# Counts left uncleared, a quarter of the Taylor heads in the count build, two-pass attention, and expert loads begun three stages earlier

**Profile.** One profiled execution on the slowest core, in us unless ns is written; L12 is line 12 of the kernel. 1 busy time (PEld: TensorE's weight loads), 2 busy tenths in 40 slices (PEclk: granted clock), 3 DMA queues, 4 the chain that ended last, 5 costly groups with the idle time before them and its releaser, 6 DMA issues. The chain is left out here.

```text
span 1114.3 us, 14837 instructions
## 1 busy us (share of the span) xinstructions
PE 930.6 (84%) x5519; PEld 599.1 (54%) x5519; DVE 481.3 (43%) x1247; ACT 245.0 (22%) x508; POOL 213.5 (19%) x221
## 2 busy tenths in 40 slices
PE   0577799999999988998889988987668985799990
PEld 0244465566556874576545544555335664477770
DVE  8879500231302123312167667775664324322231
ACT  0356421122110002310212232222214332111110
POOL 4300000000100001000177777770000000211103
PEclk9998899999999996999679999999666556799995
DMA  6300000001000012002133333330007871111102
GB/s 185 110 1 1 1 1 1 1 19 39 20 1 1 29 48 76 1 1 47 40 105 105 107 105 104 105 101 16 0 1 183 206 194 44 38 34 34 29 20 80
DMA packets 37725, 62.23 MB, mean 56 GB/s; under 512 B 6618, under 2 KB 26638, under 8 KB 37494
## 3 DMA queue, kind: packets, MB, share of 16 engines
q1 hardware_dynamic: 28291, 36.63, 11.9%
q0 software_dynamic: 8976, 24.52, 7.9%
q10 hardware_dynamic: 384, 0.07, 0.0%
HBM read 57.06 MB, written 4.15 MB: 55 GB/s over the span
## 5 line engine op out<-in xcount | busy, mean ns | idle before, releaser
L1378 POOL DMA_INDIRECT ee_got<-table,src_idx x160 | 153.4, 959 | 49.6 <-issue 47.7
L895 DVE COPY rl_sums<-rl_sum 128x375 f32<-128x375 f32 (+1 forms) x64 | 31.0, 484 | 208.8 <-PE rl_sum L785 208.8
L821 PE MATMUL rl_acc<-wide_weights,rl_sums 128*125 128x256 f32 x320 | 82.9, 390 | 1.0 <-issue 1.0
L619 ACT ACTIVATE ta_w<-ta_score,taylor_a 125x313 f32<-125x313 f32 (+1 forms) x80 | 37.3, 518 | 164.7 <-PE ta_score L595 164.7
L1170 PE MATMUL la_bank<-edge_units,m 128*128 128x512 f32 (+1 forms) x108 | 63.0, 666 | 12.6 <-ACT edge_units L1176 7.4
L785 PE MATMUL rl_sum<-counts,xs 125*128 125x375 bf16 (+1 forms) x480 | 72.1, 303 | 0.0
L532 PE MATMUL ce_ps<-ce_keys,ce_low 128*125 128x480 bf16 x158 | 49.5, 413 | 26.4 <-DVE ce_keys L514 20.6
L785 PE MATMUL rl_sum<-counts,rl_hs 125*128 125x375 bf16 (+1 forms) x480 | 70.2, 297 | 1.4 <-DVE rl_hs L876 1.1
L821 PEld LDWEIGHTS rl_acc<-wide_weights,rl_sums 128*125 128x125 f32 x320 | 55.5, 187 | 22.1 <-DVE rl_sums L895 12.8
L1472 PE MATMUL ee_tp<-m,edge_units 64*128 64x256 f32 x320 | 51.1, 430 | 13.3 <-ACT edge_units L1176 6.2
L785 PEld LDWEIGHTS rl_sum<-counts,xs 125*128 125x128 bf16 x480 | 46.5, 99 | 26.6 <-issue 9.8
(11 more groups left out here) (391 smaller groups left out, 1428.5 us busy)
## 6 DMA issues: line engine op xcount, KB each, us to landing
experts_w<-e_dram SPq DMA_DIRECT2D x16, 682.0 KB
experts_w<-e_dram SPq DMA_DIRECT2D x8, 570.0 KB
ee_got<-table,src_idx POOLq DMA_INDIRECT x160
expert_results<-mx_y SPq DMA_DIRECT2D x17, 128.0 KB, 1.7
wide_weights<-W_dram SPq DMA_DIRECT2D x2, 1024.0 KB, 17.5
wide_weights<-W_dram SPq DMA_DIRECT2D x8, 256.0 KB, 2.6
wide_weights<-f_dram SPq DMA_DIRECT2D x8, 256.0 KB, 2.8
f<-f_dram SPq DMA_DIRECT2D x1, 2048.0 KB, 7.8
```

The lines of the kernel that those rows point to most:

```text
L821: last = nc.tensor.matmul(out_of(t), sums[:, k % 3, (t - lo) * P:(t - lo) * P + P], B["W"][:, c, r, :], start=(layer == 1 and at == 0 and ...
L1378: nc.gpsimd.indirect_dma_start(got[:, n % BUFS, j, :], None, table, bass.IndirectOffsetOnAxis(ap=B["src_idx"][:, T:T + 1], axis=0)).then_i ...
```

**Starting point.**

| what | value |
|---|---|
| median of 3 runs | 1122.34 us |
| profiled execution's own time, and its span | 1116.06 us, 1114.3 us |
| busy: TensorE / VectorE / ScalarE / GpSimd | 930.6 / 481.3 / 245.0 / 213.5 us |
| granted TensorE clock, mean of the run | 0.889 |
| count build, 60 to 120 us: TensorE and VectorE busy | 44.4 and 54.2 of 60 us |
| convolution, 300 to 400 us: TensorE busy, clock | 100.0 of 100 us, 1.00 |
| attention, 850 to 870 us: TensorE busy, clock, DMA | 20.00 of 20 us, 0.50, 209 GB/s |
| whole attention stretch, 840.5 to 916.5 us, TensorE by line | scores L1770 31.2 us, values L1790 30.1 us, turns L1781 18.9 us |

**Computes.**

```python
# layer 0: convolution, twice, with a relu between
xW = einsum('ni,rio->rno', x, W);  agg = segment_sum(xW[edge_type, src], dst)
out = agg + x @ self_w + b
# Taylor attention: q, k normalised per head; kv_mod, kv and vsum are sums over the nodes
y = 0.5 * (qn qn kv_mod) + scale**2 * (qn kv) + scale**4 * vsum;  y = y[..., 1:] / y[..., :1]
# layer 1, last part
q, k = q * cos + rotate_half(q) * sin, k * cos + rotate_half(k) * sin
scores = where(causal, einsum('bhtd,bhsd->bhts', q, k) / sqrt(HD), -1e30)
y = einsum('bhts,bhsd->bhtd', softmax(scores), v);  x = x + y @ wo.T
probs = softmax(flat @ router_w.T);  tp, ti = top_k(probs, 2)
for e in range(8):
    out += weights[:, e] * (silu(flat @ w1[e].T) * (flat @ w3[e].T)) @ w2[e].T
```

**Modification.** GpSimd no longer clears `counts` (only where a second pass is taken), nor makes the wide causal mask. A few checks on the window bases are added on VectorE. The q/k/v bias is added by TensorE as a one-row matmul, and ScalarE instead of VectorE empties the product. The first 5 of the 20 Taylor units, and the sums over v, run within the count build (pairs 42 to 73). Attention takes two passes with two heads side by side in the array: the first makes scores only for each row's maximum; the second makes turned scores (keys on the partitions), adds mask and negated maximum by small bf16 matmuls, takes exp, and multiplies into values and denominators without a turn. Its result is already feature-major, so one stage goes. Loads for the later part of the program move from the first stage to the stages that need them, and the experts' weights start with the third normalisation: one expert in each of three stages, five in the attention stage.

```diff
 def load_all(nc, K, A):
-        sp.dma_start(B["sh"][:], A["sh"]).then_inc(S["gnn1_loaded"], 16)
-        sp.dma_start(B["wqkv1"][:], ...).then_inc(S["mix1_loaded"], 16)
-        sp.dma_start(B["wout1"][:], A["wout1"]).then_inc(S["mix1_loaded"], 16)
-        sp.dma_start(B["wattn"][:], ...).then_inc(S["attn_loaded"], 16)
...
-        pool.memset(B["causal"][:], 0.0).then_inc(S["pool_chain"], 1)
-        pool.memset(B["counts"][:].rearrange("p k n -> p (k n)").bitcast(F32), 0.0).then_inc(S["counts_clear"], 1)
 class TaylorInput:
     def pe_product(self, t):
         for c in range(2):
-            ... start=(c == 0), stop=(c == 1))
+            self.nc.tensor.matmul(self.banks[0][0:P, 0:512], self.xT[:, c, nodes(t)], W[:, c, 0:512], start=(c == 0), stop=False)
+        self.nc.tensor.matmul(self.banks[0][0:P, 0:512], self.one[:], bias[:, 0:512], start=False, stop=True)
...
-    def dve_add(self, t):
...
+    def act_empty(self, t):
+        act.activation(self.sq[:], self.banks[0][0:P, 0:512], ACT.Square).then_inc(self.squared, 1)
+        act.copy(self.qk[:, t, :], self.banks[0][0:P, 0:512])
+        act.copy(self.v[:, t, :], self.banks[1][0:P, 0:D]).then_inc(self.evacuated, 1)
-    PRODUCT, FACTOR, TURN = 8, 46, 52
+    PRODUCT, FACTOR, TURN = 4, 26, 30
 def count_edges(...):
+    TAYLOR = 42
         for i in range(PAIRS):                       # TensorE
             other.pe(i)
+            if i == TAYLOR - 4:
+                pe.wait_ge(other.evacuated, NT)
+                heads.pe_values()
+            k = taylor_step(i)                       # every third pair from 42 on, 10 steps
+            if k is not None:
+                heads.pe_scores(k // 2, k % 2)
+                if k % 2 == 1 and k >= 3:
+                    heads.pe_sums(k // 2 - 1)
...
-        act.wait_ge(S["counts_clear"], 1)
 def rgcn_layers(...):
-        heads.pe_values()
-            u = k // 2
+            u = k // 2 + NT
-def causal_attention(nc, K, qT, kT, v, y):
+def causal_attention(nc, K, qT, kT, v, yT):
+    first = [(t, b) for t in range(NT) for b in range(2)]
+    second = [(b, s) for b in range(2) for s in range(NT)]
+    def pe(pe):
+        for i, (t, b) in enumerate(first):
+            if i >= 2:
+                pe.wait_ge(topped, 2 * (i - 1))
+            for lo, hi in parts(0, P * t + P):
+                for j in range(2):
+                    rows = slice(HD * j, HD * j + HD)
+                    nc.tensor.matmul(bank[i % 2 * 2 + j][0:P, lo:hi], qT[rows, b, nodes(t)], kT[rows, lo:hi], start=True, stop=False,
+                                     tile_position=(HD * j, 0), skip_group_check=True)
+            ... # mask of the diagonal block, by a bf16 matmul
+        def scores(i):      # waits for both exps of i - 1; kT x qT, columns P*s to N, then the mask
+        def shift(i):       # adds the negated maxima: head_of x tops, bf16, 12 rows
+        def sums(i):        # for two heads: ones x probs into den_ps, v x probs into y_ps
+        scores(0); ...; shift(0)
+        for i in range(1, len(second)):
+            scores(i)
+            shift(i)
+            sums(i - 1)
+        sums(len(second) - 1)
+    def dve(dve):
+        for i, (t, b) in enumerate(first):
+            for j in range(2):
+                nc.vector.tensor_reduce(top[...], bank[i % 2 * 2 + j][0:P, 0:P * t + P], AX.X, ALU.max).then_inc(topped, 1)
+        ... # maxima cut in three bf16 pieces
+        for b in range(2):
+            ... # reciprocal of the denominators, product with y_ps into yT
+    def act(act):
+        for i, (b, s) in enumerate(second):
+            for j in range(2):
+                nc.scalar.activation(probs[:, i % 2, j, P * s:N], bank[j][0:P, P * s:N], ACT.Exp, scale=scale).then_inc(exped, 1)
 def program(...):
             with stage() as banks:                   # third normalisation
+                ... # wattn, rope, wo, router1
+                load_experts(nc, K, A, w13, w2, (0,))
                 layer_norm(nc, K, banks(NT, "ln3"), "ln3", B["x"], xn, B["actT"])
             with stage() as banks:
+                load_experts(nc, K, A, w13, w2, (1,))
                 rms_norm(nc, K, banks(NT, "rn1"), "rn1", xn, row(K, "ln1"), B["h"], B["actT"])
             with stage() as banks:
+                load_experts(nc, K, A, w13, w2, (2,))
                 attention_qkv(nc, K, banks(6, "aq"), B["actT"], qT, kT, v)
             with stage() as _:
-                load_experts(nc, K, A, w13, w2)
-                causal_attention(nc, K, qT, kT, v, B["h"])
+                load_experts(nc, K, A, w13, w2, range(3, NE))
+                causal_attention(nc, K, qT, kT, v, B["actT"])
-            with stage() as banks:
-                to_feature_major(nc, K, banks(NT, "ay"), "ay", ...)
```

More of the change, by code:

```diff
@@ L365, in __init__ @@
         self.qk = K.tmp("tq_qk", [P, NT, 2 * D])
+        self.one = K.tmp("tq_one", [1, P])
         self.sq = K.tmp("tq_sq", [P, 2 * D])
@@ L368, in __init__ @@
         self.factor = K.tmp("tq_factor", [P, NT, 2 * H0])
-        self.made, self.evacuated, self.added, self.squared, self.reduced, self.rooted, self.scaled, self.turned, self.turned_out = (
-            K.new(f"tq_{n}") for n in ("made", "evacuated", "added", "squared", "reduced", "rooted", "scaled", "turned", "turned_out"))
+        self.ones_ready, self.made, self.evacuated, self.squared, self.reduced, self.rooted, self.scaled, self.turned, self.turned_out = (
+            K.new(f"tq_{n}") for n in ("ones_ready", "made", "evacuated", "squared", "reduced", "rooted", "scaled", "turned", "turned_out"))
     def pe_product(self, t):
         pe, W = self.nc.tensor, self.K.buf["wqkv0"]
+        at, _ = ROWS["bqkv"]
+        bias = self.K.buf["rows"][0:1, at:at + 3 * D]
         if t == 0:
             pe.wait_ge(self.K.sem["mix0_loaded"], 16)
+            pe.wait_ge(self.K.sem["rows_loaded"], 16)
+            pe.wait_ge(self.ones_ready, 1)
             pe.wait_ge(self.before.sem, self.before.base + NT)
@@ L457, in dve, with count_edges @@
         k = i - self.TURN + 2
-        if k >= 0 and k % 4 == 0 and k // 4 < NT:
-            self.dve_scale(k // 4)
+        if 0 <= k < 2 * NT and k % 2 == 0:
+            self.dve_scale(k // 2)
     def act(self, i):
[L462 to L465, removed]
+        k = i - self.PRODUCT - 1
+        if 0 <= k < 4 * NT and k % 4 == 0:
+            self.act_empty(k // 4)
+        if i == self.FACTOR - 1:
             self.act_root()
         k = i - self.TURN - 1
-        if k >= 0 and k % 4 == 0 and k // 4 < NT:
-            self.act_turn(k // 4)
-def count_edges(nc, K, PS, counts, other, normalised, xn, xs):
+        if 0 <= k < 2 * NT and k % 2 == 0:
+            self.act_turn(k // 2)
+def count_edges(nc, K, PS, counts, other, heads, normalised, xn, xs):
     S, B = K.sem, K.buf
@@ L483, in count_edges, with taylor_step @@
     split = K.new("ce_split")
+    TAYLOR = 42
+    def taylor_step(i):
+        k = i - TAYLOR
+        return k // 3 if k >= 0 and k % 3 == 0 and k // 3 < 2 * NT else None
     @K.block.gpsimd
@@ L494, in _ @@
         nc.gpsimd.tensor_tensor(xs[:, 2], rest[:], xs[:, 1], ALU.subtract)
+        pool.wait_ge(S["bases_ready"], 1)
+        n_pass = pool.value_load(B["npass"][:], min_val=1, max_val=PASSES)
+        with pool.If(n_pass > 1):
+            pool.wait_ge(copied, PAIRS)
+            nc.gpsimd.memset(counts[:].rearrange("p k n -> p (k n)").bitcast(F32), 0.0)
     @K.block.vector
     def _(dve):
-        dve.wait_ge(S["consts"], 4)
+        dve.wait_ge(S["consts"], 3)
         dve.wait_ge(S["key_numbers"], 1)
@@ L542, in _ @@
             other.act(i)
+            k = taylor_step(i - 1)
+            if k is not None:
+                heads.act_squares(k // 2, k % 2)
             at = i % 2 * (GROUPS + 1) + i // 2
@@ L549, in _, with __init__ @@
             nc.scalar.copy(counts[0:P, :, bass.ds(base, SPAN)], PS[i % 2][0:P, 0:CARRY].rearrange("s (k n) -> s k n", n=SPAN)).then_inc(copied, 1)
+        heads.act_keep()
 class TaylorHeads:
     UNITS = 2 * 2 * NT
[L562 to L571, removed]
+    def __init__(self, nc, K, score, y_ps, den_ps, first):
+        self.nc, self.K, self.score, self.y_ps, self.den_ps, self.first = nc, K, score, y_ps, den_ps, first
+        self.qkT, self.v, self.yT, self.vs, self.ones, self.kept = (K.buf[n] for n in ("qkT", "v", "yT", "ta_vs", "ta_ones", "ta_kept"))
+        self.w = K.tmp(f"ta{first}_w", [P, 2, 4, 313])
+        self.const, self.vsum, self.scored, self.squared, self.used, self.taken = (
+            K.new(f"ta{first}_{n}") for n in ("const", "vsum", "scored", "squared", "used", "taken"))
     def unit(self, u):
@@ L589, in pe_scores @@
         quad, (lo, hi), m = self.unit(u)
+        u -= self.first
         for e in range(2):
@@ L600, in pe_sums @@
         quad, (lo, hi), m = self.unit(u)
+        u -= self.first
         pe.wait_ge(self.squared, 4 * u + 4)
-        if m == 0:
+        if m == 0 and (u >= NT or self.first == 0):
```

(137 more changed lines are left out.)

225 lines of the change are left out of this document (108 added, 117 removed).

**Outcome.** Faster: a run takes 1.1% less time than it did.

The kernel after took 1108.14 us, the median of 4 runs (1101.09 to 1112.00), against 1120.38 us for the kernel before (4 runs, 1116.91 to 1122.99). The ratio is 0.9888, with a 95% interval of 0.9848 to 0.9927: 1.1% faster. Forecast were 1080 us and a range of 1058 to 1102, so the direction was right, the time lies above the range, and the gain is less than a third of the forecast.

The account below looks back on a forecast made before the run. It took VectorE's chain to bound the start, TensorE the convolution, and half-clock TensorE plus load issue attention. Gains of 9 + 13 + 20 = 42 us gave 1080 us, 8 in 10 between 1058 and 1102.

Parts of the forecast that it names:

- The move of work into the count build: Convolution sheds 15 us of Taylor units and about 4 us of sums over v; count build charged 6 us: 13 us gained.
- Attention with its loads: First score to projection falls from 80.5 us to about 53, less 7 us for longer norm stages: 20 us gained.
- The start: Without GpSimd's clear, VectorE's 10.46 us first cast takes well under 1 us; checks cost about 1 us: 9 us gained.
- The count build: Five Taylor units, sums over v and bias matmuls enter where TensorE had 15.6 us free in 60; 6 us charged.
- The convolution: TensorE at 100% and full clock: five of 20 Taylor units leave, 15 us, and sums over v with wait, about 4.
- Attention: Paired scores made twice, long streams for values and denominators: about 50 us, partly at full clock; stretch 80.5 to about 53.
- the forecast 16 us: In attention, each of the two score passes takes 16 us at half clock, from the old scores' 31.2 us.
- Load issue: Two norm stages grow some 7 us by loads filling the queue; five experts still need about 46 us of issue.

**Why the prediction was right in direction and wrong in size.**

The main cause of the outcome: in the traces the change gains 50 us in three places (start, convolution with the step before it, attention) and gives most of it back, 24.6 us of it in the count build, where 25.6 us of work moved onto TensorE filled almost none of its idle time. The prediction had 42 us of gain; the medians show 12.2. Most of the gap lies in one term. The move of work into the count build was forecast to gain 13 us and lost 4.0 (16.75 + 3.8 - 24.6). Attention with its loads was forecast to gain 20 us and gained 10.8 (20.0 - 9.2). The start came out as forecast.

**The start: right.** The forecast was that VectorE's first cast stretches to 10.46 us because GpSimd clears the counts, and that 9 us are gained without the clear. The cast now takes 0.35 us and the first count matmul comes 9.3 us earlier. With the clear alone put back the cast took 8.89 us and ended 0.27 us after the clear, the count matmuls started 8.9 us later, and the kernel took 1122.8 us. The Trainium skill, on its page "SBUF — State Buffer", section "Who interferes with whom", says that a VectorE copy or cast in a two-port mode and a GpSimd operation exclude each other for a whole instruction. If this cast runs in such a mode, which no run shows by itself, it waits by that rule for all of the clear; the trace agrees (8.89 us against 0.35).

**The count build: the step that failed.** The forecast charged 6 us for putting five Taylor units, the sums over v and the bias matmuls there, because TensorE had 15.6 us free in 60 and VectorE was the fuller engine. It did not set the time of the work against that idle time, and gave the bias matmuls, 9.1 us, no price of their own: the work came to 25.6 us, and for a charge of 6 about 20 of them had to disappear in the build's 23 us of idle time. The build grew by 24.6 us. Over five kernels its length follows TensorE's busy time, and the idle time hardly moves (us):

| kernel | TensorE busy | count build | idle |
|---|---|---|---|
| before | 66.0 | 89.1 | 23.1 |
| after, without bias matmuls and Taylor units | 66.9 | 91.1 | 24.2 |
| after, without Taylor units | 78.4 | 101.4 | 23.0 |
| after, without bias matmuls | 82.6 | 105.7 | 23.1 |
| after | 91.6 | 113.7 | 22.1 |

Three more kernels with the build of after, changed elsewhere only, had 20.7 to 21.0 us of idle time and a build of 115.6 to 117.1 us, so lengths here are good to some 3 us.

The runs show that the idle time was not room; why differs along the loop. Over the first 28 pairs no engine was full: without the bias matmuls TensorE was busy 33.2 of 49.8 us and VectorE 36.9, yet the bias matmuls, 8.8 us of work there, made this part 7.9 us longer. In pairs 42 to 75 VectorE was full before the units came (26.43 of 26.70 us) and TensorE idle for 6.1 us; the units brought 12.3 us of work, made this part 10.9 us longer and took up 1.4 us of the idle time, after which TensorE was the fuller engine (32.9 of 37.6 us). What fits both is that work placed ahead of a count matmul in TensorE's own order delays that matmul, ScalarE's copy and the next pair, and the wait for keys or copy (25 us in both kernels) comes again afterwards. A run with more banks in flight, which would test this, was not made.

In sum the bias matmuls, 5.6 + 3.5 = 9.1 us of TensorE, cost 8.0 us (10.3 us where the Taylor units are away), and the Taylor units with the sums over v cost 12.3 us (14.6 us where the bias is away). With the bias back on VectorE, which took 4.5 us more work, the kernel took 1095.8 us, the lowest of all, though its ratio to before (0.9732 to 0.9865) overlaps that of the kernel with both undone (0.981 to 0.9864).

**The convolution: right.** Forecast were 15 us for five units and 4 us for the sums over v; 16.75 and 3.8 us went. But moving the units gains only the difference, 5.2 us in the traces (17.5 saved there, 12.3 paid in the count build). With the units put back the kernel took 1106.7 us against 1108.1, a difference within the spread.

**Attention: right in direction, the waits mis-sized.** The forecast turned 80.5 us into 53, about 50 of them TensorE's; it took 60.5. TensorE's own work came out at 50.5 us, as forecast, but its idle time was 10.0 us where the sum left 3: 1.7 in the first pass, 2.7 from the last maximum to the first uses of the shifts and of the exponentials, 0.7 later, and 5.0 of division by VectorE after the last matmul, 3.28 us of it one reciprocal. That the first pass took the forecast 16 us is in part luck: the term was meant at half clock, and the pass ran at a mean clock of 0.79 with 14.3 us of work and 1.7 of waiting. With the old attention put back, and the loads left early, the stretch took 79.6 us and the kernel 1121.9 us: the two passes, with the stage that they save, are what gained. Pairs of heads do run side by side: at half clock 375 columns of each of two heads took 1.62 us, where the old kernel needed 1.61 us for 375 of one head. The Trainium skill, page "TensorE: Matmul & The Clock Gate", section "Part 3: Packing small matmuls — row/col tiling", states that matmuls in different row groups of the array run concurrently; the trace agrees with that.

**Load issue: mechanism right, size low.** The forecast let the two norm stages grow by 7 us, since a stage lasts until the queue engine has issued its loads. The stretch from the linear projection to the first score, q/k/v included, grew by 9.2 us. With all eight experts issued in the attention stage it was 7.6 us shorter, but attention then lasted 77.0 us instead of 60.5, ended by the last issue, and the kernel took 1114.5 us. So the early loads are worth 6.4 us by the medians and 8.9 by these two stretches (16.5 less 7.6) in spite of what they cost. They pay because attention has become short: the old attention, with the same early loads, took 79.6 us against 80.5 in the kernel before, with all eight in its stage.

**Outside the change.** The trace of after has 11.8 us more in stages whose code is the same but for a few loads moved into them, 6.65 of them in the equivariant node stage. That stage took 33.05 us or about 39.7 us in eight kernels, by whether the clock fell early or late in it. The prediction had no term for this, and what decides it was not tried. The medians differ by 8.2 us more than the traces, as the profiled execution of after was its slowest and that of before a fast one; how much of the 11.8 us is in the medians was not measured.

**What to carry to other kernels.**

Idle time of an engine inside a loop that three engines run in step need not be room: size the work first, and charge work added to that engine's own order in full unless a run shows otherwise (here 25.6 us of work cost 24.6). Whether more banks or buffers in flight would let it hide was not tried. Where another engine can take the work, try that first. Before merging a small addition into a matmul chain, price it as matmuls: two one-row float32 matmuls cost 1.8 us of TensorE where the addition on VectorE cost the loop at most 0.2 us a tile. And where a stage ends only when its loads are issued, compare issue time with compute time in every stage that gets loads, not only in the last one.

**What the runs showed of the hardware.**

- TensorE busy at 100% did not bring the full clock. The old attention ran at 0.50 (1.2 GHz) for over 70 us with TensorE busy nearly all the time (20.00 of 20 us in the middle), with loads (DMA share 0.57 to 0.87) and, for its last 30 us, without any (0.00), so it did not need loads in flight to stay there. The new second pass, long streams in side-by-side tiles, was granted 1.00 after a stretch at mixed levels, in the same place of the program. The same eight matmul records with 512 and 113 columns took 2.47 us at 0.50 and 1.33 us at 1.00:

```profile
872.52 2.47 PE L1871 MATMUL ca_bank<-attn_qT,attn_kT 64*125 64x512 f32 x8 [1.62 <-DVE ca_top L1919]
...
895.26 1.33 PE L1871 MATMUL ca_bank<-attn_qT,attn_kT 64*125 64x512 f32 x8
```

- Pairing alone halved the time of the scores (750 columns of two heads in 1.62 us at 0.50, 375 of one head in 1.61 us at 0.50), and the full clock took a further 2.47 to 1.33 us. How much of attention's 20 us is each was not separated by a run, nor whether the pairs or the longer streams brought the clock. TensorE was busy 73.5 us of the old attention, all but the start at half clock, and 50.5 us of the new one at a clock between 0.65 and 1.00.
- In the attention stage of after the queue engine issued the first expert (2.05 MB in four loads) in 3.8 us, after 6 us without an issue, and each of the next ones in about 10.2 us. Over 7 us of that lie in the issue of the last load, which has only 112 KB and follows one of 570 KB. What that issue waits for no run shows.
- A reciprocal on VectorE over 128x500 float32 from PSUM took 3.28 us, the product that follows it 0.68 us.
